# A decoder megakernel on eight cores: the low halves of one layer's weights move from GpSimd to VectorE, and its padding mask from GpSimd to TensorE

## The chip, the cores and the metric

The kernel runs on the 8 cores of one Trainium2 chip. Each core computes one of eight batch rows and reads all weights for itself; nothing is exchanged between cores. The metric is the time of one execution on the device, in microseconds, of the slowest core.

## The reference, cut to what matters

Two decoder layers on 128 tokens of width 512. The change touches the second of six sublayers (called CROSS0 in the kernel, "the second layer" in the change's words): attention of 32 heads of width 128 over a context of 128 tokens, with its own fp32 weights, a position bias for each head and a padding mask.

```python
x = _rmsnorm(hidden_states, ln_weight)
h_q = (x @ w_q.T).reshape(b, lq, H, DH)
h_k = (key_value_states @ w_k.T).reshape(b, lk, H, DH)
h_v = (key_value_states @ w_v.T).reshape(b, lk, H, DH)
score = jnp.einsum('bqhd,bkhd->bhqk', h_q, h_k) + position_bias[None]
score = jax.nn.softmax(jnp.where(m, score, -jnp.inf), axis=-1)
score = jnp.where(m, score, 0.0)
out = jnp.einsum('bhqk,bkhd->bqhd', score, h_v).reshape(b, lq, H * DH) @ w_out.T
```

Around it: quantized self-attention before it (SELFATT, weights are integer codes), then a mixture of experts, a narrow self-attention (NARROW), a second attention over the context (CROSS1) and a linear layer with adapters.

## The kernel before, in words

All large weights come as 77 blocks of 512 x 512 (1 MB of fp32, four tiles of 128 x 512 side by side), in the order that `block_order` (L75) writes out. A block passes through four engines' programs:

- SP loads its two halves (tiles 0 and 1, tiles 2 and 3) into one of 5 raw slots (`load`, L199). The slot of block n is free once the low halves of block n - 5 are made: for the first half that is the count of GpSimd's tiles, for the second VectorE's.
- ScalarE makes the high half of the numbers (fp32r, rounded) of two tiles at a time, one instruction of 128x1024 (`high`, L218, instruction L229), into one of 5 split slots.
- The low half (number minus its high half) is made by GpSimd for tiles 0 and 1, one instruction of 128x512 each (`low_gpsimd`, L232, instruction L237), and by VectorE for tiles 2 and 3, one instruction of 128x1024 (`low_vector`, L240, instruction L247). `pool_tiles` (L108) holds that share. Blocks of codes have no halves.
- TensorE waits for the whole block (`wait_ready`, L250), then multiplies with 12 matmuls of 512 columns (`product`, L126: eight at L132 with the input's high half, four at L137 with its low half).

CROSS0 has 32 blocks: q, k, v and o for each of 8 steps of 4 heads (`step_blocks`, L51). Each engine's program is one stream in a fixed order. In a step TensorE makes the projections, turns probabilities and queries (L569), attends (`attend`, L719 there) and makes the scores (`scores`, L677, L705). VectorE's program of a step (`cross_attention_step`, L1267) is: copy the keys (L1265), invert the sums and scale the probabilities (L1227, L1230, L1238), the low halves of the blocks ahead (L247), add the head's bias and mask to the scores (`row_max`, L1211, L1219) and take the row maxima (L1222), the low half of the output (L1203), copy the values (L1313). In step 3 it also picks the adapter (`choose_adapter`, L1315).

The mask: VectorE writes `pad_add` (0 or -1e30) once. For each step GpSimd adds it to the step's loaded position bias, in place (`mask_heads`, L1476, instruction L1479), between the low halves that it makes. VectorE's L1219 waits for that. In SELFATT and NARROW the causal mask is instead put into the scores' bank by one product with the identity matrix (L687), ahead of the scores.

In the norm at the entrance of CROSS0 (`norm`, L1116) VectorE centres x (L1121), makes the low halves of one block between that and the statistics, and updates x (L1164). TensorE then runs the projections q0, v1, the scores of step 0, and q1 and k2.

Of the kernel before, what the change touches and what calls it, by code (L numbers as in the profile page):

```python
# [18 lines left out]
ALU = mybir.AluOpType  # L19
# [88 lines left out]
def pool_tiles(n):  # L108

    return 0 if n in CODE_NUMBER else 2  # L110
# [3 lines left out]
POOL_LOW_BEFORE = [sum(pool_tiles(m) for m in range(n)) for n in range(BLOCKS + 1)]  # L114
SPLIT_BEFORE = [sum(m not in CODE_NUMBER for m in range(n)) for n in range(BLOCKS + 1)]
# [50 lines left out]
class WeightStream:  # L166
# [32 lines left out]
    def load(self, sp, end):  # L199

        for n in self._take("load", end):
            layer, kind, i = ORDER[n]
            for half in range(2):
                a, z = KT // 2 * half, KT // 2 * (half + 1)
                old = n - RAW_SLOTS
                if old in CODE_NUMBER:
                    sp.wait_ge(self.used, old + 1)
                elif old >= 0:
                    if pool_tiles(old) > a:
                        sp.wait_ge(self.pool_low, POOL_LOW_BEFORE[old] + min(pool_tiles(old), z))  # L210
                    if pool_tiles(old) < z:
                        sp.wait_ge(self.dve_low, SPLIT_BEFORE[old] + 1)
                to = self.raw_tiles(n, a, z)
                if n in CODE_NUMBER:
                    to = to.bitcast(I32)
                sp.dma_start(to, self.dram[layer, kind][i, :, a * TILE:z * TILE]).then_inc(self.loaded[n % RAW_SLOTS][half], 16)
# [23 lines left out]
    def low_vector(self, dve, end):  # L240

        for n in self._take("dve", end):
            if n in CODE_NUMBER:
                continue
            a = pool_tiles(n)
            dve.wait_ge(self.high_done, 2 * SPLIT_BEFORE[n] + 2)
            dve.tensor_tensor(self.split_tiles(n, LO, a, KT), self.raw_tiles(n, a, KT),  # L247
                              as_f32(self.split_tiles(n, HI, a, KT)), ALU.subtract).then_inc(self.dve_low, 1)

    def wait_ready(self, pe, n):  # L250
        pe.wait_ge(self.pool_low, POOL_LOW_BEFORE[n + 1])
        pe.wait_ge(self.dve_low, SPLIT_BEFORE[n + 1])

# [7 lines left out]
def decoder(nc, a, out):  # L261
    with ExitStack() as ctx:
# [45 lines left out]
        pad_add = sb("pad_add", [128, S])  # L308
# [105 lines left out]
        mask_ready, head_mask_ready = sem("mask_ready"), sem("head_mask_ready")  # L414
# [140 lines left out]
        def _(pe):  # L555
# [52 lines left out]
            def project(task, between=nothing):  # L608
# [16 lines left out]
                stream.wait_ready(pe, n)  # L625
# [6 lines left out]
                def each(part, kt):  # L632
                    if part == HI:
                        broadcast_between(n, kt)
                    if fresh and part == HI:
# [9 lines left out]
            def output(layer, s, between):  # L645
# [14 lines left out]
                stream.wait_ready(pe, n)  # L660

                def each(part, h):
                    for half, heads in parts(layer, s):
# [13 lines left out]
            def scores(layer, s):  # L677
                bank = score_bank(layer, s)
                masks = layer in (SELFATT, NARROW)
                if layer == NARROW and s >= 3:  # L680
                    pe.wait_ge(exped, at(layer, s - 3))
                if masks:
                    if (layer, s) == (SELFATT, 0):
                        pe.wait_ge(causal_ready, 2)
                    if layer == NARROW and s <= 1:
                        pe.wait_ge(kv1_ready, 3 + s)
                    pe.matmul(bank, identR[:], causal4[:].rearrange("p h k -> p (h k)"), start=True, stop=False,  # L687
                              skip_group_check=True)
# [395 lines left out]
        def _(dve):  # L1084
# [126 lines left out]
            def row_max(layer, s):  # L1211
                for part, heads in parts(layer, s):
# [254 lines left out]
        def _(pool):  # L1467
# [56 lines left out]
            pool.wait_ge(mask_ready, 1)  # L1524
            mask_heads(0)
            low((CROSS0, "k", 1))
            for s in range(STEPS + 1):
                for task in step_blocks(CROSS0, s):
                    low(task)
                if s + 1 < STEPS:  # L1530
                    mask_heads(s + 1)
# [145 lines left out]
```

## Time and profile before

| what | us |
| --- | --- |
| median of the runs shown | 430.31 |
| their lowest and highest | 427.24, 430.39 |
| the profiled execution, on the device | 431.3 |
| its span, first to last instruction of the slowest core (core 4) | 429.7 |
| spans of its eight cores | 419.3 to 429.7 |

The profile is that of one execution. "Granted clock" is the share of its full clock that TensorE was allowed; "releaser" is what ended an engine's idle time. In the views PE is TensorE, PEld its weight loads, DVE VectorE, ACT ScalarE, POOL GpSimd, SPq the queue of SP.

### The profile page before, as it was taken

The page shows a single profiled execution, that of the slowest core. Times are in us where ns is not written, and L with a number is a line of the kernel's source. Part 1 is how long each engine was busy: PE and PEld are TensorE (multiplying, and loading weights), DVE is VectorE, ACT ScalarE, POOL GpSimd, SP SyncE. Part 2 cuts the span into 40 slices and gives each one's busy share as a digit, 9 for nine tenths or more (in the row PEclk, how much of TensorE's full clock was granted, in tenths as well). Part 3 has the DMA queues.
Part 4 walks back from the last instruction along what each step waited for, and adds up shares of the span by engine and source line. Part 5 has one row for each costly group of instructions (what it writes and reads, how often), then busy time and mean ns, then how long its engine had stood idle before and what let it go on. Part 6 is the DMA issues. An engine that isn't in the chain of part 4 may idle for free.

```text
span 429.7 us, 6373 instructions; the slowest of 8 cores (419.3 to 429.7 us)
## 1 busy us (share of the span) xinstructions
PE 394.4 (92%) x1686; PEld 286.2 (67%) x1686; DVE 295.6 (69%) x409; ACT 241.5 (56%) x541; POOL 214.9 (50%) x151
## 2 busy tenths in 40 slices
PE   2899999999999597999699999898999989999996
PEld 2355554555566376878588887676678777888764
DVE  2688565765544988999998979555794457668733
ACT  4013433344666676986777778256562366778630
POOL 0012111110436799999989988444800186555401
PEclk9899999999999988999888888778887788889999
DMA  6989886554887999989999998754465048893000
GB/s 198 283 252 249 186 275 193 193 173 135 238 252 230 259 306 278 339 230 249 336 301 307 301 254 256 211 149 87 109 202 140 3 138 191 260 212 83 0 2 24
DMA packets 26738, 86.82 MB, mean 202 GB/s; under 512 B 4128, under 2 KB 4896, under 8 KB 26704
## 3 DMA queue, kind: packets, MB, share of 16 engines
q1 hardware_dynamic: 26704, 86.42, 70.6%
q8 instruction: 15, 0.25, 0.2%
q14 instruction: 19, 0.16, 0.1%
HBM read 86.14 MB, written 0.26 MB: 201 GB/s over the span
## 4 chain that ended last, share of the span: by engine, by line
PE 70%; DVE 15%; issue 6%; DMA 4%; SPq 1%; ACT 1%; POOL 1%; DVEq 0%; ACTq 0%; POOLq 0%
PE proj_bank L132 13%; PE proj_bank L137 7%; PE y_bank L132 7%; PE proj_bank L148 6%; PE y_bank L148 6%; PE score_bank L705 5%; DVE weights_split L247 5%; PE y_bank L137 4%; PE turn_bank L569 4%; DMA weights_raw<-weights_k 4%; PE outT_bank L727 3%; PE probsT_bank L569 3%; PE outT_bank L719 2%; PE outT_bank L724 2%; PE proj_bank L564 2%
## 5 line engine op out<-in xcount | busy, mean ns | idle before, releaser
L237 POOL TENSOR_TENSOR weights_split<-weights_raw,weights_split 128x512 fp32r<-128x512 f32 x114 | 178.1, 1591 | 55.2 <-ACT weights_split L229 55.2
L229 ACT ACTIVATE weights_split<-weights_raw 128x1024 fp32r<-128x1024 f32 x114 | 115.7, 1052 | 26.0 <-PE y_bank L137 12.0
L247 DVE TENSOR_TENSOR weights_split<-weights_raw,weights_split 128x1024 fp32r<-128x1024 f32 x57 | 106.6, 1886 | 12.7 <-ACT weights_split L229 10.7
L1474 POOL TENSOR_TENSOR q_tok<-direct,crossed 128x512 f32<-128x512 f32 x9 | 12.3, 1370 | 72.2 <-DVE crossed L1180 71.7
L132 PE MATMUL proj_bank<-weights_split,contextT 128*128 128x512 f32 x160 | 45.0, 423 | 3.0 <-DVE weights_split L247 3.0
L148 PE MATMUL y_bank<-weights_raw,v_step 128*128 128x512 f32 x88 | 45.0, 610 | 0.0
L132 PE MATMUL proj_bank<-weights_split,xT 128*128 128x512 f32 x144 | 40.9, 430 | 1.7 <-DVE weights_split L247 1.5
L132 PE MATMUL y_bank<-weights_split,outT 128*128 128x512 f32 x144 | 39.2, 418 | 0.3 <-ACT outT L929 0.2
L132 PEld LDWEIGHTS proj_bank<-weights_split,contextT 128*128 128x128 f32 x160 | 31.5, 202 | 10.6 <-issue 4.5
L920 ACT ACTIVATE probs<-score_bank,neg_max 128x128 f32<-128x128 f32 x74 | 26.2, 368 | 14.9 <-DVE neg_max L1222 14.9
L132 PEld LDWEIGHTS y_bank<-weights_split,outT 128*128 128x128 f32 x144 | 29.2, 205 | 7.3 <-issue 1.2
L132 PEld LDWEIGHTS proj_bank<-weights_split,xT 128*128 128x128 f32 x144 | 28.2, 207 | 7.5 <-issue 2.7
L148 PE MATMUL proj_bank<-weights_raw,v_step 128*128 128x512 f32 x64 | 32.6, 591 | 0.0
L1222 DVE TENSOR_REDUCE neg_max<-score_bank 128x4 f32<-128x512 f32 (+1 forms) x19 | 12.8, 676 | 28.5 <-PE score_bank L705 26.1
L911 ACT ACTIVATE probsT<-probsT_bank 128x512 f32<-128x512 f32 (+1 forms) x24 | 13.9, 579 | 32.5 <-PE probsT_bank L569 32.2
L1492 POOL TENSOR_TENSOR factor<-var_eps,minus_half 128x1 f32<-128x1 f32 x5 | 2.8, 551 | 53.3 <-DVE var_eps L1153 53.1
L564 PE MATMUL proj_bank<-scales,row_choice 128*128 128x512 f32 x33 | 19.3, 586 | 10.4 <-DVE scales L1338 7.6
L1101 DVE SCALAR_TENSOR_TENSOR weights_raw<-weights_raw,proj_bank 128x512 f32<-128x512 int32 x33 | 22.6, 684 | 8.2 <-DMA weights_raw<-weights_q 4.0
L1101 DVE SCALAR_TENSOR_TENSOR weights_raw<-weights_raw,turn_bank 128x512 f32<-128x512 int32 x33 | 22.6, 684 | 5.7 <-PE turn_bank L564 5.5
L564 PE MATMUL turn_bank<-scales,row_choice 128*128 128x512 f32 x33 | 24.2, 735 | 0.1
L137 PE MATMUL proj_bank<-weights_split,contextT 128*128 128x512 f32 x80 | 24.1, 427 | 0.0
L137 PE MATMUL y_bank<-weights_split,outT 128*128 128x512 f32 x72 | 23.8, 458 | 0.0
(215 smaller groups left out, 687.7 us busy)
## 6 DMA issues: line engine op xcount, KB each, us to landing
weights_raw<-weights_q SPq DMA_DIRECT2D x50, 512.0 KB, 7.7
weights_raw<-weights_o SPq DMA_DIRECT2D x50, 512.0 KB, 7.1
weights_raw<-weights_k SPq DMA_DIRECT2D x24, 512.0 KB, 8.3
weights_raw<-weights_v SPq DMA_DIRECT2D x24, 512.0 KB, 8.5
head_mask<-in_position_bias SPq DMA_DIRECT2D x8, 256.0 KB, 7.9
weights_raw<-weights_moe_a SPq DMA_DIRECT2D x2, 512.0 KB, 6.5
weights_raw<-weights_moe_b SPq DMA_DIRECT2D x2, 512.0 KB, 7.2
weights_raw<-weights_ffn_w SPq DMA_DIRECT2D x2, 512.0 KB, 5.9
```

The lines of the kernel that those rows point to most:

```text
L132: pe.matmul(out, stationary(HI, kt), moving(part, kt), start=first and kt == 0 and part == HI, stop=False, skip_group_check=True)
L137: done = pe.matmul(out, stationary(LO, kt), moving(HI, kt), start=False, stop=last and kt == KT - 1, skip_group_check=True)
L148: done = pe.matmul(out, stationary(kt), moving(kt), start=first and kt == 0, stop=last and kt == KT - 1, skip_group_check=True)
L229: act.activation(self.split_tiles(n, HI, half * h, half * (h + 1)), self.raw_tiles(n, half * h, half * (h + 1)), ACT.Copy).then_inc(self.h ...
L237: pool.tensor_tensor(self.split_tiles(n, LO, t, t + 1), self.raw_tiles(n, t, t + 1), as_f32(self.split_tiles(n, HI, t, t + 1)), ALU.subtra ...
L247: dve.tensor_tensor(self.split_tiles(n, LO, a, KT), self.raw_tiles(n, a, KT), as_f32(self.split_tiles(n, HI, a, KT)), ALU.subtract).then_i ...
L564: pe.matmul(bcast_bank(r), row_choice[:, row:row + 1].broadcast_to([128, 128]), scales[:, r // SCALE_ROWS, :], start=True, stop=True).then ...
L569: last = pe.transpose(bank[:, h * 128:(h + 1) * 128], tok[:, h * 128:(h + 1) * 128], ident[:])
L705: last = pe.matmul(bank[:, h * 128:(h + 1) * 128], qT[:, h, :], keys, start=not masks, stop=True, skip_group_check=True)
L911: act.activation(probsT[:, cols_of(heads)], turned_probs(layer, s, part)[0][:, cols_of(heads)], ACT.Copy)\
L920: last = act.activation(probs_slot(layer, s)[:, h * S:(h + 1) * S], src[:, h * S:(h + 1) * S], ACT.Exp, bias=neg_max[:, slot(layer, s), h: ...
L1101: dve.scalar_tensor_tensor(raw, raw.bitcast(I32), 8.0, bcast_bank(r), ALU.subtract, ALU.mult)\
```

## The change

- `pool_tiles`: for blocks of CROSS0 GpSimd makes the low half of tile 0 only; elsewhere it stays at two tiles.
- `low_vector`: VectorE makes the rest in one instruction for each half block. In CROSS0 that is tile 1 (128x512) and tiles 2 and 3 (128x1024); elsewhere still one instruction.
- SP's release of a raw slot and TensorE's waits count these parts. TensorE's wait for a block is parted: for the first half ahead of tile 0, for the second ahead of tile 2 (`whole_block` still waits for both at its start).
- `mask_heads` is gone. `pad_add` is fp32r, and `scores` puts it into the bank of CROSS0's scores with an identity product (in the last step two products of two heads each), after which the score matmuls add to it. L1219 adds the bias alone and waits for its DMA.

```diff
 def pool_tiles(n):
-    return 0 if n in CODE_NUMBER else 2
+    if n in CODE_NUMBER:
+        return 0
+    return 1 if ORDER[n][0] == CROSS0 else 2
+def vector_parts(n):
+    half = KT // 2
+    return [(max(pool_tiles(n), half * h), half * (h + 1)) for h in range(2)
+            if n not in CODE_NUMBER and pool_tiles(n) < half * (h + 1)]
...
                     if pool_tiles(old) < z:
-                        sp.wait_ge(self.dve_low, SPLIT_BEFORE[old] + 1)
+                        sp.wait_ge(self.dve_low, self.vector_done(old, half))
...
-            a = pool_tiles(n)
-            dve.wait_ge(self.high_done, 2 * SPLIT_BEFORE[n] + 2)
-            dve.tensor_tensor(self.split_tiles(n, LO, a, KT), self.raw_tiles(n, a, KT),
-                              as_f32(self.split_tiles(n, HI, a, KT)), ALU.subtract).then_inc(self.dve_low, 1)
+            for a, z in vector_parts(n):
+                dve.wait_ge(self.high_done, 2 * SPLIT_BEFORE[n] + z // 2)
+                dve.tensor_tensor(self.split_tiles(n, LO, a, z), self.raw_tiles(n, a, z),
+                                  as_f32(self.split_tiles(n, HI, a, z)), ALU.subtract).then_inc(self.dve_low, 1)
+    def vector_done(self, n, half):
+        return DVE_LOW_BEFORE[n + 1] - (half == 0 and len(vector_parts(n)) == 2)
+    def wait_half_ready(self, pe, n, half):
+        a, z = KT // 2 * half, KT // 2 * (half + 1)
+        if pool_tiles(n) > a:
+            pe.wait_ge(self.pool_low, POOL_LOW_BEFORE[n] + min(pool_tiles(n), z))
+        if pool_tiles(n) < z:
+            pe.wait_ge(self.dve_low, self.vector_done(n, half))
...
-                stream.wait_ready(pe, n)
...
+                    if part == HI and kt % 2 == 0:
+                        stream.wait_half_ready(pe, n, kt // 2)
...
-                masks = layer in (SELFATT, NARROW)
+                masks = layer != CROSS1
...
+                    if (layer, s) == (CROSS0, 0):
+                        pe.wait_ge(mask_ready, 1)
+                    for part, heads in parts(layer, s):
+                        added = pad_add[:].unsqueeze(1).broadcast_to([128, len(heads), S]) if layer == CROSS0 else causal4[:]
+                        pe.matmul(heads4(score_bank(layer, s, part))[:, heads.start:heads.stop], identR[:], added,
+                                  start=True, stop=False, skip_group_check=True)
...
-                        dve.wait_ge(head_mask_ready, s + 1)
+                        dve.wait_ge(head_bias_loaded[s % 3], 16 * (s // 3 + 1))
...
-            def mask_heads(s):
-                pool.wait_ge(head_bias_loaded[s % 3], 16 * (s // 3 + 1))
-                pool.tensor_tensor(head_mask[:, s % 3], head_mask[:, s % 3],
-                                   pad_add[:].unsqueeze(1).broadcast_to([128, G, S]), ALU.add)\
-                    .then_inc(head_mask_ready, 1)
```

## Rows read from the trace of the kernel before

**Rows 1.** Spans and mean granted clock, three of the eight cores.
```profile
core 0: 421.5 us, clock 0.968
core 2: 427.8 us, clock 0.914
core 4: 429.7 us, clock 0.906
```

**Rows 2.** Busy time by stretch, core 0, then 4: PE, PEld, DVE, ACT, POOL, clock, DMA.
```profile
229.00:245.00 16.00, 16.00 (x89) 13.59 (x88) 15.69 (x13) 13.62 (x24) 16.00 (x10) 1.00 0.94 307
...
229.00:245.00 16.00, 16.00 (x76) 13.74 (x75) 13.73 (x13) 12.01 (x22) 15.59 (x10) 0.81 0.99 299
```

**Rows 3.** Timeline of PE, core 4: attend of steps 0, 3, 4, 5.
```profile
164.96 2.05 PE L719 MATMUL outT_bank<-probsT,v_step 128*128 128x128 f32 x8 [0.32 <-ACT probsT L911]
...
214.92 1.36 PE L719 MATMUL outT_bank<-probsT,v_step 128*128 128x128 f32 x8
230.74 1.24 PE L719 MATMUL outT_bank<-probsT,v_step 128*128 128x128 f32 x8
247.06 1.24 PE L719 MATMUL outT_bank<-probsT,v_step 128*128 128x128 f32 x8
```

**Rows 4.** Timeline of PE, core 0: attend of steps 4 and 5.
```profile
227.85 1.05 PE L719 MATMUL outT_bank<-probsT,v_step 128*128 128x128 f32 x8
242.11 1.05 PE L719 MATMUL outT_bank<-probsT,v_step 128*128 128x128 f32 x8
```

**Rows 5.** Timeline of DVE, core 4, with GpSimd at work and without.
```profile
204.91 1.26 DVE L1318 CAST starts_f<-starts_i 128x4 f32<-128x4 int32 x1
...
233.22 0.69 DVE L1219 TENSOR_TENSOR masked_scores<-score_bank,head_mask 128x512 f32<-128x512 f32 x1 [0.95 <-PE score_bank L705]
...
239.49 1.66 DVE L1238 TENSOR_TENSOR probs<-probs,inv_sum 128x512 f32<-128x512 f32 x1
241.07 6.76 DVE L247 TENSOR_TENSOR weights_split<-weights_raw,weights_split 128x1024 fp32r<-128x1024 f32 x3
...
317.98 1.22 DVE L247 TENSOR_TENSOR weights_split<-weights_raw,weights_split 128x1024 fp32r<-128x1024 f32 x1
...
351.33 0.69 DVE L1238 TENSOR_TENSOR probs<-probs,inv_sum 128x512 f32<-128x512 f32 x1
```

**Rows 6.** GpSimd: core 0's low halves of a step; core 4's mask (least, median, most).
```profile
225.48 14.45 POOL L237 TENSOR_TENSOR weights_split<-weights_raw,weights_split 128x512 fp32r<-128x512 f32 x8
...
L1479 POOL TENSOR_TENSOR head_mask<-head_mask,pad_add x8: 1280/1738/2263, 147.9 to 256.8; 128x512 f32<-128x512 f32 x8
```

**Rows 7.** Timeline, core 4: the entrance of CROSS0 on DVE, PE and ACT.
```profile
138.02 2.35 DVE L1121 SCALAR_TENSOR_TENSOR centered<-row_sum,x_stream 128x256 f32<-128x256 f32 x2
140.29 2.29 DVE L247 TENSOR_TENSOR weights_split<-weights_raw,weights_split 128x1024 fp32r<-128x1024 f32 x1
...
146.99 2.03 DVE L247 TENSOR_TENSOR weights_split<-weights_raw,weights_split 128x1024 fp32r<-128x1024 f32 x1 [0.17 <-DVE x_stream L1164]
...
142.83 2.06 PE L132 MATMUL proj_bank<-weights_split,xT 128*128 128x512 f32 x8 [1.47 <-DVE weights_split L247]
...
149.16 2.49 PE L132 MATMUL proj_bank<-weights_split,contextT 128*128 128x512 f32 x8 [3.00 <-DVE weights_split L247]
...
163.50 0.63 PE L569 MATMUL probsT_bank<-ident,probs 128*128 128x128 f32 x4 [2.39 <-DVE probs L1238]
...
149.75 1.06 ACT L229 ACTIVATE weights_split<-weights_raw 128x1024 fp32r<-128x1024 f32 x1 [0.86 <-DMA weights_raw<-weights_v]
```

**Rows 8.** Timeline of PE, core 4: the longest wait inside CROSS0.
```profile
211.79 0.77 PE L569 MATMUL probsT_bank<-ident,probs 128*128 128x128 f32 x4 [3.61 <-DVE probs L1238]
```

**Rows 9.** Chain that ended last, core 4: an identity product; eight matmuls at clock 0.81.
```profile
120.92 0.23 PE score_bank L687
...
236.72 2.10 PE proj_bank L132 x8
```

**Rows 10.** Timeline of POOL, core 4, at the last step of CROSS0.
```profile
267.47 2.50 POOL L237 TENSOR_TENSOR weights_split<-weights_raw,weights_split 128x512 fp32r<-128x512 f32 x2 [2.02 <-ACT weights_split L229]
```

More of the change, by code:

```diff
@@ L108, in pool_tiles @@
 def pool_tiles(n):
-    return 0 if n in CODE_NUMBER else 2
+    if n in CODE_NUMBER:
+        return 0
+    return 1 if ORDER[n][0] == CROSS0 else 2
 POOL_TILES = [(n, t) for n in range(BLOCKS) for t in range(pool_tiles(n))]
 POOL_LOW_BEFORE = [sum(pool_tiles(m) for m in range(n)) for n in range(BLOCKS + 1)]
+def vector_parts(n):
+    half = KT // 2
+    return [(max(pool_tiles(n), half * h), half * (h + 1)) for h in range(2)
+            if n not in CODE_NUMBER and pool_tiles(n) < half * (h + 1)]
+DVE_LOW_BEFORE = [sum(len(vector_parts(m)) for m in range(n)) for n in range(BLOCKS + 1)]
 SPLIT_BEFORE = [sum(m not in CODE_NUMBER for m in range(n)) for n in range(BLOCKS + 1)]
@@ L242, in low_vector @@
         for n in self._take("dve", end):
-            if n in CODE_NUMBER:
-                continue
-            a = pool_tiles(n)
-            dve.wait_ge(self.high_done, 2 * SPLIT_BEFORE[n] + 2)
-            dve.tensor_tensor(self.split_tiles(n, LO, a, KT), self.raw_tiles(n, a, KT),
-                              as_f32(self.split_tiles(n, HI, a, KT)), ALU.subtract).then_inc(self.dve_low, 1)
+            for a, z in vector_parts(n):
[10 more added lines that the diff above has]
+            pe.wait_ge(self.dve_low, self.vector_done(n, half))
     def wait_ready(self, pe, n):
-        pe.wait_ge(self.pool_low, POOL_LOW_BEFORE[n + 1])
-        pe.wait_ge(self.dve_low, SPLIT_BEFORE[n + 1])
+        for half in range(2):
+            self.wait_half_ready(pe, n, half)
     def wait_dequantized(self, pe, n, t):
@@ L307, in decoder @@
         mask_bytes = sb("mask_bytes", [128, S], U8)
-        pad_add = sb("pad_add", [128, S])
+        pad_add = sb("pad_add", [128, S], F32R)
         row_any = sb("row_any", [128, 1])
@@ L413, in decoder @@
         small_high, small_ready = sem("small_high"), sem("small_ready")
-        mask_ready, head_mask_ready = sem("mask_ready"), sem("head_mask_ready")
+        mask_ready = sem("mask_ready")
         causal_ready = sem("causal_ready")
@@ L659, in output @@
                     return
-                stream.wait_ready(pe, n)
                 def each(part, h):
+                    if part == HI and h % 2 == 0:
+                        stream.wait_half_ready(pe, n, h // 2)
                     for half, heads in parts(layer, s):
@@ L686, in scores @@
                         pe.wait_ge(kv1_ready, 3 + s)
-                    pe.matmul(bank, identR[:], causal4[:].rearrange("p h k -> p (h k)"), start=True, stop=False,
-                              skip_group_check=True)
+                    if (layer, s) == (CROSS0, 0):
[4 more added lines that the diff above has]
+                                  start=True, stop=False, skip_group_check=True)
                 if layer == NARROW:
@@ L1523, in _ @@
             low((SELFATT, "o", STEPS - 1), hold=2)
-            pool.wait_ge(mask_ready, 1)
-            mask_heads(0)
             low((CROSS0, "k", 1))
@@ L1529, in _ @@
                     low(task)
-                if s + 1 < STEPS:
-                    mask_heads(s + 1)
             norm(NORM_OF["moe"])
```

## The prediction

> **What bounds the kernel now.** I read the table of cores first, because the metric is the slowest core. Cores with much the same program differ by 8 us, and they differ in TensorE's granted clock: 0.968 on core 0, 0.906 on core 4 [rows 1]. So there are two kinds of core, and the change has to be judged on both. The busy time by stretch shows them in the middle of CROSS0 [rows 2]. On core 4 the clock is 0.81 and PE is busy all 16 us while VectorE has 2.3 us to spare: PE is the bound. On core 0 the clock is 1.00, and GpSimd is busy all 16 us and VectorE 15.69. PE is shown full there too, but the ends of its matmuls are modelled, and it passes more of them (89 against 76). DMA is close behind on both, at 0.94 and 0.99 of its engines' time and about 300 GB/s.
>
> The attend matmuls mark the steps. On core 4 a step at clock 0.81 takes 247.06 - 230.74 = 16.3 us [rows 3], on core 0 at full clock 242.11 - 227.85 = 14.3 us [rows 4]. PE's own work at full clock would be 0.81 x 16.3 = 13.2 us.
>
> Why VectorE and GpSimd are slow is in the timeline of VectorE [rows 5]. An L247 takes 1.22 us when GpSimd does nothing, and 6.76 / 3 = 2.25 us each beside it. L1238 goes from 0.69 to 1.66 us. A cast of 128x4 numbers, which can't be long by itself, takes 1.26 us. So an instruction that is hit pays some 1.0 us whatever its size: it waits for GpSimd's instruction to end. L1219, which reads PSUM, takes 0.69 us beside a working GpSimd and pays nothing. GpSimd pays the other way round: 14.45 / 8 = 1.81 us for a tile [rows 6] where the least for the same shape is 1.28 (the mask's least, in the same group).
>
> Waits of PE that the change can reach, on core 4: 1.47 us and 3.00 us for L247 and 2.39 us for the probabilities at the entrance [rows 7], and 3.61 us for the probabilities at the end of step 3 [rows 8].
>
> **The change part by part.** *GpSimd.* A step loses four tiles and the mask: before 14.45 + 1.74 = 16.2 us, after 4 x 1.28 = 5.1 us alone, some 7 us with waits. It is no bound any more. What hid the mask before was nothing on full-clock cores, where GpSimd was full.
>
> *VectorE.* It gains a 128x512 for each block, 0.69 us alone, of which some 0.08 overlaps the next, so I take 0.6 [rows 5]. In a step the four L247 and L1238 before were 4 x 2.25 + 1.66 = 10.7 us. Alone the new ones are 4 x (0.6 + 1.2) + 0.7 = 7.9 us. To that come hits. There are now nine instructions that can be hit where there were five, but only four tiles of GpSimd to hit them, and a tile can delay one instruction by about 1.0 us: 0 to 4 us. So 7.9 to 11.9 against 10.7, a change of -2.8 to +1.2 us in a step. I take 2.5 hits, 10.4: a little better than before. At clock 0.81 VectorE had over 2 us to spare, so even the upper end changes nothing there. In step 3, three small instructions of the adapter's choice are also hit less.
>
> A rule speaks against this part. The Trainium skill, "SBUF — State Buffer", in its notes on the shared port pair, says that a VectorE instruction with two SBUF inputs and a GpSimd instruction exclude each other for a whole instruction; whoever is second is fully blocked. By it, cutting VectorE's work into more instructions is more occasions to queue, and one hit may cost a whole GpSimd tile. With the trace's 1.28 us for a tile the sum's upper end would be 7.9 + 5.1 = 13.0 instead of 11.9 us. The trace's 1.0 us decides for my sum.
>
> *TensorE.* One identity product in each step. The same product at L687 took 0.23 us in the chain; at clock 0.81 eight matmuls of that width take 2.10 us, so 0.26 us [rows 9]. On a PE-bound core all of it is on the path. The first one falls into a wait for qT and is hidden. Bounds: 0 if PE waits anyway, 0.5 (twice the product) if its weight load stands beside it uncovered. The parted waits put one more wait into each CROSS0 block. The q0 product, which already has a wait at its middle, took 2.06 us for its eight [rows 7], no longer than eight others: I take 0, and at most 0.05 x 32 = 1.6 us, an estimate from the excess of 2.49 over 2.06 in the same group shared by eight matmuls. Blocks of later layers wait as often as before: 0.
>
> *What is moved.* VectorE's first part waits for the first half's high, the second for the second's, where it waited for both: behind it stand keys, probabilities and the next maxima, and none waits for more than before. SP's first-half slots now wait for VectorE too, but never later than the second half already did. L1219 waits for the bias DMA alone. The tail: after 262 us the blocks ahead are those of the next layers, which keep two GpSimd tiles, and the pair at 267.47 [rows 10] that delays the last probabilities stays. I take 0 there.
>
> *The entrance* [rows 7]. GpSimd holds three tiles here (k1, q0, v1) instead of six. The centring still meets v1's tile and wins 0.35 us; the L247 for q0 goes from 2.29 to 1.8, ending 0.8 us earlier; the update of x still meets a tile. The low half for v1 then begins at 146.0; its first part ends at 146.7, and PE may begin v1 there instead of at 149.16: -2.4 us. What is late next is a DMA: v2's first half lands at 149.75, ScalarE makes its high half before it copies the queries, so the scores of step 0 come near 151.5 instead of 154.0. VectorE must then still make q2's low half, which hangs on the next landings; a part of the gain is lost. I take -2.0 us at attend 0; bounds -3 (all kept) and -0.5 (the landings take it).
>
> *Steps 1 to 3*, attend 0 to attend 3: 214.92 - 164.96 = 50.0 us on core 4 [rows 3], at full clock for the most part and with the wait of [rows 8] in them. If the clock is 1.0 afterwards, DMA or VectorE sets the pace: four blocks and a bias, 4 x 1.05 + 0.26 = 4.46 MB, at 307 GB/s [rows 2] are 14.5 us, so 43.5 us, -6.5. If the clock is 0.81, it is 3 x (16.3 + 0.26) = 49.7 us, -0.3. PE will have fewer gaps, and cores with fewer gaps were the ones with the low clock; so nearer to the low end, -1.5.
>
> *Steps 4 to 7* on core 4, now wholly at 0.81: step 4 took 230.74 - 214.92 = 15.8 us because a part of it had full clock, and becomes 16.6 (+0.7); three more products, +0.8. Sum +1.5.
>
> **The sum**, on the profiled execution: -2.0 - 1.5 + 1.5 = -2.0 us, 431.3 to 429.3 on the device. Its span is 429.7, 1.6 us less than its device time, and that stays. It lies 1.0 us over the median of the runs shown, so against that median: 430.3 - 2.0 = 428.3. Core 2, at 0.81 throughout, has less to win in steps 1 to 3 and no step 4 to lose: it stays under core 4.
>
> **Rivals.** *(a) The cores keep their full clock through steps 1 to 3.* For: core 0 kept it through a pace of 14.3 us. Against: it kept it while GpSimd held PE back. Then -2.0 - 6.5 + 0.8, near -7.5: 423 us.
>
> *(b) The lock turns against VectorE: slower.* The mechanism is the nine short instructions at L247 and L1238, and its place is every step. With all four tiles hitting, a VectorE step is 3.95 us of work that isn't hit (five like L1219 and two small ones) plus 11.9 to 13.0: 15.9 to 17.0 us. It decides once it passes PE's 16.6 us, and in the entrance, where VectorE has no slack: each block's low half there then costs 0.6 more than I took, four of them 2.4 us. With 0.4 x 7 us over the steps: 428.3 + 2.4 + 2.8 = 433.5, near +3. For: GpSimd now waits for VectorE's instructions too and may take the port between its two parts. Against: GpSimd has half the work and its tiles end early.
>
> *(c) Only the added product counts.* PE-bound cores gain nothing at the entrance since the landings take it, and pay 8 x 0.26 = 2.1 us: 431.5 or so.
>
> *(d) The change does what it says but GpSimd's relief reaches only cores that don't set the time* is the low end of the main case: 430 us.
>
> **How the numbers follow.** Main case with (d) 0.55, (a) 0.25, (b) 0.10, (c) 0.10. The main case's own range is 426 to 431. The range 422.5 to 432.5 takes in (a), (c) and a part of (b). About 1% (4.3 us) is what a measurement of this kernel can tell from no change. Faster by more than that (under 426.0): (a) and the main case's favourable edge, 0.30. Slower by more (over 434.6): a part of (b), 0.08. Within: 0.62.
>
> **What would show it.** GpSimd's busy share in 150 to 260 us falls from full to under a half; L247 has 128x1024 near 1.3 to 1.9 us and a 128x512 of 0.7 to 1.7 us; PE's wait for L247 before v1 (3.00 us) is under 1 us; the wait of 3.61 us is under 1.5; steps at clock 0.81 take 16.6 us. The prediction is wrong if steps at 0.81 grow beyond 16.9 (product or waits dearer), if PE waits for L247 inside the steps, or if full clock holds on the slowest core.

## The result, and the profile after

The changed kernel takes 425.16 us (median of 5 runs, 420.71 to 440.61) against 430.11 us before (5 runs on the same chip): ratio 0.985, 95% interval 0.980 to 0.990. Measured again on another chip it is 423.81 us and 0.984 (0.978 to 0.989). I had forecast 428.3 us and had 0.62 on "within 1%"; it is 1.5% faster. Medians are over all runs, ratios leave disturbed runs such as the 440.61 us out, so a ratio can differ from the quotient of the medians.

The table of cores after, to set beside [rows 1]:

```profile
core 0: 417.7 us, clock 0.966
...
core 5: 421.8 us, clock 0.941
...
core 7: 422.4 us, clock 0.954
```

The profiled execution took 423.96 us. The first thing to see is that no core is at 0.91, where six of eight were. So a part of the difference between these two executions comes with the clock, and I come back to how much.

The page's busy time by engine, and two of its costliest groups (count, busy time and mean, then the idle time before them):

```profile
PE 386.2 (91%) x1695; PEld 276.7 (65%) x1695; DVE 302.8 (72%) x441; ACT 239.7 (57%) x541; POOL 143.2 (34%) x111
...
L249 POOL TENSOR_TENSOR weights_split<-weights_raw,weights_split 128x512 fp32r<-128x512 f32 x82 | 120.8, 1487 | 119.7 <-ACT weights_split L241 119.5
L257 DVE TENSOR_TENSOR weights_split<-weights_raw,weights_split 128x512 fp32r<-128x512 f32 (+1 forms) x89 | 123.3, 1424 | 10.9 <-ACT weights_split L241 8.9
```

GpSimd was at 214.9 us and 151 instructions; it is at 143.2 and 111 (L237 is now L249, L247 is L257). VectorE went from 295.6 to 302.8 us.

The busy time by stretch in the middle of CROSS0, cores 0 and 7, to set beside [rows 2]:

```profile
229.00:245.00 16.00, 15.82 (x86) 13.06 (x85) 15.58 (x17) 11.79 (x21) 7.93 (x5) 1.00 0.97 292
```

```profile
229.00:245.00 16.00, 15.81 (x88) 13.18 (x87) 15.69 (x17) 12.89 (x24) 7.61 (x6) 1.00 0.99 309
```

GpSimd is half empty, VectorE has 15.58 and 15.69 of 16 us, and DMA is at 0.97 and 0.99. The bound has moved to VectorE, with DMA right behind.

PE's timeline on core 7, with what it waited for, to set beside [rows 3, 7, 8]:

```profile
145.96 1.17 PE L144 MATMUL proj_bank<-weights_split,contextT 128*128 128x512 f32 x4 [1.67 <-DVE weights_split L257]
148.20 2.04 PE L144 MATMUL proj_bank<-weights_split,contextT 128*128 128x512 f32 x4 [1.07 <-DVE weights_split L257]
...
162.74 0.63 PE L590 MATMUL probsT_bank<-ident,probs 128*128 128x128 f32 x4 [2.09 <-DVE probs L1265]
...
210.08 0.63 PE L590 MATMUL probsT_bank<-ident,probs 128*128 128x128 f32 x4 [1.12 <-DVE probs L1265]
...
227.88 1.13 PE L746 MATMUL outT_bank<-probsT,v_step 128*128 128x128 f32 x8 [0.87 <-ACT probsT L938]
...
242.79 1.13 PE L746 MATMUL outT_bank<-probsT,v_step 128*128 128x128 f32 x8 [0.19 <-ACT probsT L938]
```

v1 now starts by halves (x4 twice), but its two waits together are 2.74 us where one of 3.00 was. The 3.61 us is down to 1.12. The step between the last two lines is 14.91 us.

**Where the time went.** From the starts of the attend matmuls (L719, now L746) and of the first update of the residual ahead of CROSS0 I worked out four stretches for each core. Medians over the cores of one kernel, in us, parted by mean granted clock (high: above 0.935). The rows below the third are experiments of the next section:

| kernel | cores | entrance | attend 0 to 3 | 3 to 5 | 5 to 7 |
|---|---|---|---|---|---|
| before | 2 high | 26.5 | 50.0 | 29.3 | 27.3 |
| before | 6 low | 27.1 | 50.1 | 32.6 | 25.5 |
| after | 8 high | 26.0 | 47.6 | 30.9 | 24.9 |
| share alone, whole waits, mask on GpSimd (e5) | 8 high | 28.9 | 48.5 | 31.8 | 26.1 |
| mask product and halves, no share (e6) | 8 high | 27.3 | 48.2 | 30.8 | 23.9 |
| product beside GpSimd's mask (e10) | 8 high | 28.4 | 50.0 | 29.5 | 27.0 |
| GpSimd's additions go nowhere (e13) | 8 high | 27.1 | 50.0 | 29.8 | 26.3 |
| GpSimd without CROSS0 tiles (e4) | 4 high | 24.8 | 46.5 | 29.2 | 24.9 |
| GpSimd without CROSS0 tiles (e4) | 4 low | 24.8 | 51.2 | 33.2 | 24.0 |

One pair of entries should have stopped me before: attend 0 to 3 took 50 us on all cores before, whatever their clock for the rest. The busy time by stretch of the kernel before over that stretch, cores 0 and 4, and core 2, which had the low clock already there, shows why:

```profile
163.00:213.00 50.00, 45.70 (x228) 38.32 (x229) 46.25 (x42) 39.06 (x67) 50.00 (x29) 0.94 0.94 293
```

```profile
163.00:213.00 50.00, 45.09 (x232) 37.69 (x232) 46.35 (x42) 38.87 (x66) 50.00 (x30) 0.96 0.96 289
```

```profile
163.00:213.00 50.00, 48.33 (x224) 41.29 (x224) 44.82 (x41) 38.08 (x65) 50.00 (x30) 0.83 0.97 292
```

GpSimd is busy 50.00 of 50.00 us on all three, while core 4's clock there is 0.96 and its PE has 5 us to spare. On core 2, at 0.83, PE is busy 48.33 us: there PE and GpSimd stand at nearly the same height, and that both kinds of core take 50 us is a coincidence. With GpSimd empty (e4 in the table) cores at high clock take 46.5 us, those at low clock 51.2. So GpSimd was the bound of this stretch on cores 0, 1, 4 and 5, whose clock there was 0.93 to 0.96; on the other four, at 0.82 to 0.84, its relief alone wins nothing. The same view after, core 0, over 164 to 211 us, most of its attend 0 to 3 (162.3 to 208.6):

```profile
164.00:211.00 47.00, 45.39 (x243) 37.73 (x242) 44.72 (x53) 38.77 (x67) 22.32 (x14) 1.00 0.98 305
```

How GpSimd holds the others back is in the DMA queue's own waits in 163 to 213 us (total us, times, longest), core 0, before and after:

```profile
SPq L210 <- POOL weights_split L237: 27.6, 11, 5.2
SPq L212 <- DVE weights_split L247: 5.0, 3, 3.6
```

```profile
SPq L224 <- DVE weights_split L257: 18.8, 14, 3.8
...
SPq L222 <- POOL weights_split L249: 2.8, 2, 2.0
```

The queue that fetches weights stood 27.6 us waiting for GpSimd to free a buffer, and 2.8 us after (17.1 and 3.2 us on core 4). What it waits for now is VectorE. Its waits in sum are hardly shorter, 37.0 us before and 35.4 after on core 0, since those for VectorE's masked scores, ahead of the biases, grew from 1.9 to 10.2 us. What changed is which engine holds it.

### The profile page after: what moved, and what is told of

The parts are those of the page before. It is cut to its first block, busy times and chain, and to the rows that moved or that the text cites. A ratio compares the mean times of both kernels' runs of the same rounds, so it can differ in the third digit from the quotient of the medians.

```text
span 422.4 us, 6439 instructions; the slowest of 8 cores (417.3 to 422.4 us)
## 1 busy us (share of the span) xinstructions
PE 386.2 (91%) x1695; PEld 276.7 (65%) x1695; DVE 302.8 (72%) x441; ACT 239.7 (57%) x541; POOL 143.2 (34%) x111
## 4 chain that ended last, share of the span: by engine, by line
PE 64%; DVE 18%; issue 8%; DMA 5%; ACT 3%; DVEq 1%; SPq 0%; POOL 0%; ACTq 0%; POOLq 0%
PE proj_bank L144 10%; PE y_bank L160 7%; DVE weights_split L257 7%; PE y_bank L144 6%; PE proj_bank L149 6%; PE proj_bank L160 5%; PE score_bank L732 4%; PE y_bank L149 3%; PE turn_bank L590 3%; PE outT_bank L754 3%; DMA weights_raw<-weights_o 3%; PE probsT_bank L590 3%; DMA weights_raw<-weights_k 2%; PE proj_bank L585 2%; PE outT_bank L751 1%
## 5 line engine op out<-in xcount | busy, mean ns | idle before, releaser
L249 POOL TENSOR_TENSOR weights_split<-weights_raw,weights_split 128x512 fp32r<-128x512 f32 x82 | 120.8, 1487 | 119.7 <-ACT weights_split L241 119.5
L257 DVE TENSOR_TENSOR weights_split<-weights_raw,weights_split 128x512 fp32r<-128x512 f32 (+1 forms) x89 | 123.3, 1424 | 10.9 <-ACT weights_split L241 8.9
L144 PE MATMUL proj_bank<-weights_split,contextT 128*128 128x512 f32 x160 | 44.4, 416 | 2.9 <-DVE weights_split L257 2.7
L144 PE MATMUL proj_bank<-weights_split,xT 128*128 128x512 f32 x144 | 39.7, 420 | 1.3 <-DVE v_all L1356 1.0
L144 PEld LDWEIGHTS proj_bank<-weights_split,contextT 128*128 128x128 f32 x160 | 30.3, 196 | 11.5 <-issue 5.5
L144 PE MATMUL y_bank<-weights_split,outT 128*128 128x512 f32 x144 | 37.4, 402 | 0.2 <-ACT outT L956 0.2
L947 ACT ACTIVATE probs<-score_bank,neg_max 128x128 f32<-128x128 f32 x74 | 26.3, 369 | 14.6 <-DVE neg_max L1249 14.5
L160 PE MATMUL proj_bank<-weights_raw,v_step 128*128 128x512 f32 x64 | 32.6, 592 | 0.0
L144 PEld LDWEIGHTS y_bank<-weights_split,outT 128*128 128x128 f32 x144 | 27.4, 193 | 7.2 <-issue 0.8
L144 PEld LDWEIGHTS proj_bank<-weights_split,xT 128*128 128x128 f32 x144 | 27.2, 199 | 7.2 <-issue 2.2
L585 PE MATMUL turn_bank<-scales,row_choice 128*128 128x512 f32 x33 | 24.9, 753 | 0.0
L160 PEld LDWEIGHTS y_bank<-weights_raw,v_step 128*128 128x128 f32 x88 | 16.6, 196 | 11.6 <-issue 10.4
L149 PE MATMUL proj_bank<-weights_split,contextT 128*128 128x512 f32 x80 | 23.3, 415 | 0.0
L947 ACT ACTIVATE probs<-masked_scores,neg_max 128x128 f32<-128x128 f32 x32 | 12.6, 394 | 18.2 <-DVE neg_max L1249 18.2
```

Source lines behind the costliest of these rows:

```text
L144: pe.matmul(out, stationary(HI, kt), moving(part, kt), start=first and kt == 0 and part == HI, stop=False, skip_group_check=True)
L149: done = pe.matmul(out, stationary(LO, kt), moving(HI, kt), start=False, stop=last and kt == KT - 1, skip_group_check=True)
L160: done = pe.matmul(out, stationary(kt), moving(kt), start=first and kt == 0, stop=last and kt == KT - 1, skip_group_check=True)
L249: pool.tensor_tensor(self.split_tiles(n, LO, t, t + 1), self.raw_tiles(n, t, t + 1), as_f32(self.split_tiles(n, HI, t, t + 1)), ALU.subtra ...
L257: dve.tensor_tensor(self.split_tiles(n, LO, a, z), self.raw_tiles(n, a, z), as_f32(self.split_tiles(n, HI, a, z)), ALU.subtract).then_inc( ...
L585: pe.matmul(bcast_bank(r), row_choice[:, row:row + 1].broadcast_to([128, 128]), scales[:, r // SCALE_ROWS, :], start=True, stop=True).then ...
```

## The experiments

The change has three parts: the share (GpSimd one tile, VectorE three, in two parts), the mask (an identity product on PE, none on GpSimd), and the waits by halves on PE. The first three experiments do each alone. Ratios are against the kernel before on the same chip, with the 95% interval.

**e1: the share alone.** From before: `pool_tiles` and `vector_parts` as in the change, PE still waiting for a whole block, GpSimd still adding the mask.

```diff
-    return 0 if n in CODE_NUMBER else 2
+    return 1 if ORDER[n][0] == CROSS0 else 2
```

> Only the share moves: GpSimd makes one tile of a CROSS0 block and VectorE three in two instructions; the mask stays on GpSimd (L1479 again) and TensorE waits for whole blocks. Theory (lock): what pays is that fewer GpSimd instructions hit VectorE's. GpSimd then holds 5 instructions in a step where the change has 4 and before had 9, so most of the gain is here: ratio 0.985 to 0.992. Rival (clock): the gain is the higher granted clock of the changed kernel and comes from a lighter TensorE program of whatever kind; then the ratio goes with the mean clock of the slow cores, and cores at 0.96 to 0.97 in both kernels have equal spans. Rival (mask): the share gives nothing, since VectorE becomes full at 15.7 of 16 us: ratio 1.00.

431.61 us, ratio 1.002 (0.998 to 1.005): nothing. One side effect of the edit had to be looked at. `hold=2` at the entrance counts GpSimd's tiles, and with one for a block it means two blocks, so the first mask goes ahead of v1's tile. GpSimd, then PE, on core 4:

```profile
142.40 1.29 POOL L1500 TENSOR_TENSOR head_mask<-head_mask,pad_add 128x512 f32<-128x512 f32 x1
143.65 3.39 POOL L249 TENSOR_TENSOR weights_split<-weights_raw,weights_split 128x512 fp32r<-128x512 f32 x2
```

```profile
148.27 3.75 PE L144 MATMUL proj_bank<-weights_split,contextT 128*128 128x512 f32 x8 [4.67 <-DVE weights_split L257]
```

PE's wait before v1 grew to 4.67 us. I took that for the price of this order, and repeated the experiment with the old one.

**e5: the share with `hold=1`.**

```diff
-            low((SELFATT, "o", STEPS - 1), hold=2)
+            low((SELFATT, "o", STEPS - 1), hold=1)
```

> The share alone as in the first experiment, but GpSimd holds back one tile instead of two ahead of its first mask instruction, so that v1's tile is made first, as before the change. Theory (order): the entrance of 29 to 31 us there came from v1's tile standing behind the mask; now it is 25.5 to 26.5 us and cores at full clock end at 420 to 421 us, ratio 0.990 to 0.997. Rival (the share is worth nothing even so): entrance 26.5 to 27.7 us as before, cores at full clock at 422 to 424 us, ratio 1.00.

430.14 us, 1.001 (0.997 to 1.004). The order was not the price: v1's tile now comes first, the entrance still takes 28.9 us (I had expected 25.5 to 26.5), and PE still waits 3.08 to 4.68 us before v1, against 1.75 to 3.00 in the kernel before. On core 0, VectorE and PE:

```profile
143.59 3.71 DVE L257 TENSOR_TENSOR weights_split<-weights_raw,weights_split 128x512 fp32r<-128x512 f32 x2 [0.17 <-DVE x_stream L1185]
```

```profile
147.45 3.75 PE L144 MATMUL proj_bank<-weights_split,contextT 128*128 128x512 f32 x8 [4.40 <-DVE weights_split L257]
```

VectorE makes v1's low half in two instructions, 3.71 us together where one took 2.03 to 2.04 before, and PE waits for both. In the changed kernel the half waits let PE begin between them.

The share alone is worth nothing, and not for want of relief of GpSimd. In the table attend 0 to 3 does gain 1.5 us (50.0 to 48.5), but the entrance and attend 3 to 5 lose 2.4 and 2.5. The busy time by stretch, core 0:

```profile
229.00:245.00 16.00, 14.94 (x78) 11.88 (x76) 15.69 (x17) 11.96 (x22) 8.87 (x6) 1.00 0.94 275
```

and two lines of VectorE's timeline on that core:

```profile
237.90 1.82 DVE L257 TENSOR_TENSOR weights_split<-weights_raw,weights_split 128x512 fp32r<-128x512 f32 x2
...
241.05 1.68 DVE L1259 TENSOR_TENSOR probs<-probs,inv_sum 128x512 f32<-128x512 f32 x1
```

GpSimd is at 8.87 of 16 us, and now VectorE at 15.69 paces PE, which is down to 14.94. The probabilities' scaling is still hit by a mask instruction (1.68 us, against 0.69 after the whole change). GpSimd's row for it on that core:

```profile
240.89 1.29 POOL L1500 TENSOR_TENSOR head_mask<-head_mask,pad_add 128x512 f32<-128x512 f32 x1
```

It ends at 242.18, and the scaling, begun at 241.05, ends 0.55 us later, at 242.73.

**e2: the mask alone.** Product on PE as in the change, `mask_heads` gone from GpSimd, two tiles for each engine, whole waits.

> Only the mask moves to TensorE by the identity product; GpSimd keeps two tiles of a block. Theory (lock): GpSimd goes from 9 to 8 instructions in a step and is still full; PE gains 0.23 to 0.26 us a step: ratio 0.996 to 1.003. Rival (mask): the mask on GpSimd was what made it the bound, and its loss gives the whole gain: ratio 0.985 to 0.990, with GpSimd under 14 us busy of 16 in 229 to 245 us.

427.97 us, 0.981 (0.971 to 0.991). The ratio rests on two of six runs, which scatter from 420.35 to 454.74 us, so the cores' spans are the better witness: those at high clock have a mean of 415.9 us (22 readings) against 422.9 in the kernel before on this chip (74), those at 0.90 to 0.93 of 424.6 (18) against 428.0 (102). This part alone has the whole gain, on both kinds of core.

**e3: the halves alone.** Only PE's waits, and SP's that go with them.

```diff
-                stream.wait_ready(pe, n)
...
+                    if part == HI and kt % 2 == 0:
+                        stream.wait_half_ready(pe, n, kt // 2)
```

> Only TensorE's waits are parted by half blocks; share and mask as before. PE waited for a block's low halves only at the entrance (1.47 and 3.00 us). Theory: the second half is the one made last by VectorE, and GpSimd's two tiles are done before it, so the q0 and v1 products may begin up to 1 us earlier but end at the same time or 0.5 us earlier: ratio 0.998 to 1.001. Rival: the parted waits alone win the 3 us at the entrance: ratio 0.993.

430.16 us, 0.998 (0.995 to 1.001): nothing to be measured.

**e6: the change without the share** (mask and halves), and **e7: the changed kernel again**, on the chip of e5.

```diff
-    return 1 if ORDER[n][0] == CROSS0 else 2
+    return 2
```

> The change without its share: mask by the identity product and half waits, GpSimd keeps two tiles. Theory (the mask carries the gain): as the mask alone, cores at full clock at 415 to 417 us and cores at 0.91 at 424 to 425, ratio 0.978 to 0.988; steps at full clock of 14.5 us against 15.4 of the changed kernel, since VectorE does not carry the extra tile; and more cores with the low clock than in the changed kernel. Rival (both parts are needed): ratio 0.990 to 1.000.

> The changed kernel unaltered, on the chip and beside the runs of the others. Theory: ratio 0.980 to 0.990 as measured before, with cores at full clock near 419 us and most cores (some 85 of 100) at full clock. Rival (the high clock belonged to the chip or the hour of its first measurement): 40 to 60 of 100 cores at full clock, ratio 0.990 to 0.995.

e6 424.33 us, 0.985 (0.980 to 0.991); e7 423.81 us, 0.984 (0.978 to 0.989). They can't be told apart; neither can their cores at high clock (418.8 and 418.9 us in the mean), where I had expected 415 to 417 for e6. The busy time of e6 in 229 to 245 us, core 0:

```profile
229.00:245.00 16.00, 14.25 (x76) 11.76 (x75) 10.84 (x12) 12.28 (x21) 14.15 (x10) 1.00 0.99 316
```

On this core no compute engine is full: VectorE 10.84, GpSimd 14.15, PE 14.25, and DMA 0.99. Over the eight cores VectorE has 10.84 to 15.58, GpSimd 12.02 to 15.44 and DMA 0.96 to 1.00. With the mask gone GpSimd has slack on all of them and the transfers look like the next bound, which no run here tested; the share then only moves load between two engines of which neither decides.

**e9 and e10: what the mask is worth, from both sides.** e9 takes it from GpSimd and puts it nowhere: the padding mask of CROSS0 is left out of the computation. e10 adds the product on PE and leaves GpSimd's mask where it was, so that it is added twice.

```diff
-                if s + 1 < STEPS:
-                    mask_heads(s + 1)
```

> The kernel before with no padding mask in the second layer at all (neither GpSimd's eight instructions nor an identity product): this leaves a part of the computation out. It tells what GpSimd's relief is worth without TensorE's price. Theory (GpSimd's eight mask instructions cost their own time, since GpSimd is full and each one hits a VectorE instruction): ratio 0.980 to 0.987, the same gain as the change or 0 to 2 us more. Rival (the identity product itself helps, for example by holding PE's granted clock up): ratio 0.993 or more.

> The kernel before with the identity product added while GpSimd keeps its mask instructions, so the mask is added twice. It prices the product alone. Theory: 8 x 0.26 us on cores bound by TensorE at clock 0.81, nothing on the others: ratio 1.000 to 1.005, full-clock cores unchanged. Rival (the product helps): ratio under 0.995.

e9 423.30 us, 0.980 (0.974 to 0.986); e10 429.42 us, 0.997 (0.994 to 1.001). The gain is that of taking eight instructions from GpSimd; the eight products cost nothing measurable. In e10 GpSimd is as full as before, core 0:

```profile
229.00:245.00 16.00, 16.00 (x85) 13.46 (x85) 15.68 (x14) 12.58 (x22) 16.00 (x10) 1.00 0.98 277
```

**e13: load or chain?** The mask on GpSimd could hurt in two ways: by its load, or because VectorE's masked scores wait for it behind the tiles in GpSimd's queue. So GpSimd kept eight additions of the same size at the same places, on a buffer that nobody reads until the fourth layer, and the product on PE did the masking.

```diff
-                        dve.wait_ge(head_mask_ready, s + 1)
+                        dve.wait_ge(head_bias_loaded[s % 3], 16 * (s // 3 + 1))
...
-                pool.tensor_tensor(head_mask[:, s % 3], head_mask[:, s % 3],
+                pool.tensor_tensor(heads4(crossed[:]), heads4(crossed[:]),
```

> The mask is added by the identity product, and GpSimd still makes eight additions of a 128x512 at the places where it made the mask, on the buffer crossed, which nobody reads before the fourth layer: VectorE waits for the bias's DMA alone, as in the changed kernel, and GpSimd carries the load of the kernel before. Theory A (the load: GpSimd is the bound up to attend 3, and its tiles release the slots of the weights late): as the kernel before, ratio 0.99 to 1.00, attend 0 to 3 in 49 to 50 us on cores at full clock, GpSimd without idle time there. Theory B (the chain: the masked scores wait for the mask behind the tiles in GpSimd's queue): the gain of the change comes in full, ratio 0.98 to 0.985, attend 0 to 3 in 46 to 48 us.

426.38 us against 427.18, 0.998 (0.995 to 1.001): it is the load. The gain is gone although nobody waits for the additions. The additions both fill GpSimd and hit VectorE, as the mask did; which of the two costs more no run here separates. Busy time by stretch and the DMA queue's waits in 163 to 213 us, core 0, are those of the kernel before:

```profile
163.00:213.00 50.00, 46.61 (x235) 39.32 (x236) 45.72 (x42) 38.93 (x67) 50.00 (x29) 0.95 0.97 294
```

```profile
SPq L210 <- POOL weights_split L237: 27.5, 11, 5.2
```

The chain had a small part of its own. In the last step of the kernel before, core 0, VectorE did wait for the mask:

```profile
258.84 0.42 DVE L1219 TENSOR_TENSOR masked_scores<-score_bank,head_mask 128x256 f32<-128x256 f32 x1 [1.25 <-POOL head_mask L1479]
```

In e13 that wait is gone, and attend 5 to 7 is 26.3 us where it was 27.3, and 27.0 in e10 with the same load and the same product: some 1 us, too little for the ratio to show.

**e4, e12 and e11: other shares.** e4, repeated as e12, gives GpSimd no CROSS0 tile at all and VectorE two 128x1024 for each block; e11 keeps one tile on GpSimd and makes VectorE's three in one instruction of 128x1536.

```diff
-    return 1 if ORDER[n][0] == CROSS0 else 2
+    return 0 if ORDER[n][0] == CROSS0 else 2
```

> The change, with GpSimd's last tile of a CROSS0 block given to VectorE too: two instructions of 128x1024 for a block, none on GpSimd. Theory (lock, hits cost 1.0 us whatever the size): VectorE's step is 3.95 us unhit, 8 x 1.14 + 0.7 = 9.8 us of the others, together 13.8 us with no hit at all, against 15.5 in the changed kernel: faster than the change, ratio to before 0.975 to 0.985, steps at 14.2 to 14.5 us where DMA (14.5) or PE (13.5) is next. Rival (work): VectorE is full because of the work it holds, so more work makes it slower than the change: ratio 0.99 to 1.01, steps of 16 us.

> The kernel of the fourth experiment again, on a chip and beside runs of its own: GpSimd makes no low half in the second layer. Theory: no hits at all in the steps, so cores at full clock end 8 to 9 us under those of before and 3 us under the changed kernel's; ratio to before 0.975 to 0.983. Rival (the next bound, DMA at over 300 GB/s or the low clock, takes it): ratio 0.983 to 0.988, as the change.

> The change with VectorE's three tiles of a CROSS0 block in one instruction of 128x1536 instead of 128x512 and 128x1024: 9 VectorE instructions that can be hit in a step become 5. Theory (a hit is caused by a GpSimd tile, and there are four of those either way): steps shorter by 0 to 0.6 us (four instruction starts), the entrance longer by up to 1 us since TensorE's first half waits for all three tiles: ratio to before 0.980 to 0.988, as the change. Rival (every VectorE instruction pays when it starts): 4 us less in a step, VectorE no bound, ratio 0.97.

e4 425.38 us, 0.982 (0.973 to 0.990); e12 425.77, 0.988 (0.982 to 0.994); e11 425.03, 0.980 (0.973 to 0.987). All as the change. Their cores at high clock are faster (e12's span 411.5 in the median against 418.4 after; over all its runs 413.7 in the mean, against 416.5 in e9 on the same chip), but the cores at low clock, at 421 to 425 us in e12, set the time. e4 also shows the step at 0.81 with the added product, core 7:

```profile
211.82 1.24 PE L746 MATMUL outT_bank<-probsT,v_step 128*128 128x128 f32 x8
228.41 1.24 PE L746 MATMUL outT_bank<-probsT,v_step 128*128 128x128 f32 x8
244.99 1.24 PE L746 MATMUL outT_bank<-probsT,v_step 128*128 128x128 f32 x8
```

244.99 - 228.41 = 16.6 us. No version beat the changed kernel by what a measurement can tell.

## Why the prediction was right and wrong

The forecast was a gain of 2 us; the medians show 5, inside the range and on the side that had 0.30. It got the sign and the mechanism's outline; that the time fell inside the range is in part luck, since several terms are wrong and their errors partly cancel (the entrance 1.5 us too good, the tail 2.4 us too bad).

**"It is no bound any more": right.** GpSimd's share fell from full to under a half, VectorE came to 15.69 of 16 us.

**What bounds the kernel: right for cores at low clock, not followed for the others.** I read the busy time in 229 to 245 us, and knew that core 4 had nearly full clock in attend 0 to 3, but didn't ask what set its 50.0 us. It was GpSimd, busy all of them. "Steps 1 to 3, -1.5" was a guess between two ends, PE at 0.81 (49.7 us) and DMA at full clock (43.5 us), and GpSimd, the bound that was in force, was in neither. The runs show -2.4 (50.0 to 47.6) on cores at high clock, and 46.3 us, not 43.5, on core 0, which had full clock all through. For cores at low clock the end with PE was right: 51.2 us in e4. e13 shows that it is GpSimd's load: at unchanged load the 50.0 us stay.

**The mask: priced right, not followed.** I had its 1.74 us a step and that nothing hid it on full-clock cores. In the sum it stands only as part of GpSimd's load, together with the four tiles, as if both were relief of one kind. They aren't: four tiles move to an engine that was itself at 15.69 of 16, so what GpSimd gains VectorE loses (e5, 1.001); the mask moves to PE, where it costs nothing measurable (e10) and relieves both sides of the lock.

**VectorE, 10.4 us a step for the low halves and the probabilities: too low by less than 1 us.** The hits can be counted in the timeline of VectorE after, core 7, in a step whose four blocks are all CROSS0's:

```profile
218.05 0.69 DVE L1249 TENSOR_REDUCE neg_max<-masked_scores 128x4 f32<-128x512 f32 x1
...
219.85 1.82 DVE L257 TENSOR_TENSOR weights_split<-weights_raw,weights_split 128x512 fp32r<-128x512 f32 x2
...
223.03 0.69 DVE L1265 TENSOR_TENSOR probs<-probs,inv_sum 128x512 f32<-128x512 f32 x1
223.64 8.64 DVE L257 TENSOR_TENSOR weights_split<-weights_raw,weights_split 128x512 fp32r<-128x512 f32 x6
...
232.98 0.69 DVE L1249 TENSOR_REDUCE neg_max<-masked_scores 128x4 f32<-128x512 f32 x1
```

1.82 + 0.69 + 8.64 = 11.2 us, in a step of 232.98 - 218.05 = 14.9 us. Alone they would be 7.9, so three hits of 1.1 us where I took 2.5 of 1.0: the mechanism was right and its size nearly. With 15.69 of 16 us VectorE is full on a full-clock core. Attend 3 to 5 became longer there, 29.3 to 30.9 us, and I had no term for that. Rival (b) had a mechanism for it, with the threshold at PE's 16.6 us, but at full clock the threshold is PE's 13.2 us and DMA's 14.5 us. That it is this mechanism isn't shown: e6 took 30.8 us too, without the extra tile for VectorE and with DMA at 0.99, while e4, with no GpSimd tile of CROSS0 to hit them, took 29.2. The Trainium skill's rule ("SBUF — State Buffer", the shared port pair), that whoever is second is blocked for the whole instruction, agrees with the rows of e5 above: the scaling that begins beside GpSimd's instruction ends after it, in 1.68 us instead of 0.69. What such a hit costs is 1.0 to 1.1 us, though, and not the 1.28 us of a whole tile that I had reckoned from the rule.

**The added product, 0.26 us a step: right where PE is the bound** (16.6 us a step at 0.81, as forecast), and of less weight than in the sum (0.8 us), since e10 costs nothing that can be measured and e2 and e9 can't be told apart.

**"The tail: I take 0": wrong.** Attend 5 to 7 gave 2.4 us on high-clock cores (27.3 to 24.9). I looked at the pair of tiles at 267.47 alone, and not at the mask of the last step, at 256.47 on core 0, for which VectorE waited 1.25 us, nor at the backlog in front of it. The pair of [rows 10] did stay, as I said; GpSimd's timeline after, core 7:

```profile
263.34 2.51 POOL L249 TENSOR_TENSOR weights_split<-weights_raw,weights_split 128x512 fp32r<-128x512 f32 x2 [1.86 <-ACT weights_split L241]
```

**Entrance -2.0: too much.** It came to -0.5 in the median (26.5 to 26.0), my bound for landings that take it, but most of it was never won at v1. The entrance begins, on core 4 before and core 7 after, at

```profile
137.22 0.69 DVE L1114 SCALAR_TENSOR_TENSOR x_stream<-y_bank,x_stream 128x512 f32<-128x512 f32 x1 [1.58 <-PE y_bank L148]
```

```profile
136.33 0.69 DVE L1141 SCALAR_TENSOR_TENSOR x_stream<-y_bank,x_stream 128x512 f32<-128x512 f32 x1 [1.35 <-PE y_bank L160]
```

v1's first half began 145.96 - 136.33 = 9.6 us later, as worked out (146.7 - 137.22 = 9.5). But its second half began at 148.20, 11.9 us later, and the whole block had begun 149.16 - 137.22 = 11.9 us later before. The step that failed is that PE could run v1 through once its first part is there: VectorE's second instruction was hit too, and PE waited 1.67 and 1.07 us, not under 1 us.

**"Steps 4 to 7, +1.5": didn't come** in this profile, since no core stayed at 0.81; where one does (e4), attend 3 to 5 is 33.2 us against 32.6 before, +0.6. The sign of that part was right for such cores.

**How much is clock?** Between the two profiled executions, slowest core to slowest core, the span fell by 7.3 us, but only 3.7 us of it lie between the start of the entrance and attend 7; in a later stage that neither share nor mask touches 2.9 us come with the clock (0.79 there before, 0.96 after). So "full clock holds on the slowest core", which I had named as what would make me wrong, did happen. It isn't the cause of the gain: on the chip of e7 nine in ten core readings of the kernel before had the high clock too (mean span of those 424.4 us), and e7's, all of them high, have 418.9 us, 5.5 less. The four stretches of the table add up to 133.1 us before and 129.4 after on such cores, so 3.7 of the 5.5 us lie there; where the rest lies one profiled execution of each doesn't show. Whether the change also makes the high clock more frequent is open. With the same kernel before it was 4 in 10 readings on one chip and 9 in 10 on another. On the chip of e9 it was 66 of 152 before, and more in every version run there, also in e10, which wins nothing: 60 of 96 in e10, 42 of 48 in e9, 38 of 48 in e11, 32 of 48 in e12. A version that makes VectorE clear a spare buffer three times a step, so that PE idles (e8), found no room in SBUF and gave no time.

So rival (a) named the outcome on the slowest core, but put 6.5 us of it into steps 1 to 3, which gave 2.4; (c) and (d) fell; (b)'s hits were there on full-clock cores, three a step, but the kernel didn't get slower.

## What to carry to other kernels

A bound belongs to a stretch: before a sum is made on it, check the busy time of every engine in each stretch that has a term, and compare cores at different clocks. That a stretch takes the same time at either clock doesn't yet name its bound: here GpSimd set it on one kind of core and PE on the other, and only a run without GpSimd's load parted them. Where two engines exclude each other, moving a part of the work from one to the other was worth nothing with one of them near full on either side (e5). Moving all of it ended the hits and made cores at high clock faster (413.7 us in e12 against 416.5 in e9), but not the slowest ones. Work that leaves the pair for a third engine with cover pays, and a small instruction can then be worth more than four large ones. An engine that frees buffers holds back the transfers, and PE's waits don't name it; the DMA queue's waits do.

## What I had not expected of the hardware

The granted clock differs between pairs of cores of one die: in the kernel before, cores 0 and 1 had a mean of 0.97, cores 2 and 3 of 0.91. The low clock costs a core of the kernel before some 5 us: on the chip of e2, those above 0.935 had a mean span of 422.9 us, those at 0.90 to 0.93 one of 428.0. In e4, on the same chip, it is 9 us (414.3 and 423.1). What the clock costs depends on what else holds the core back. The same kernel's median was 427.18 us on the chip of e13, where 102 of 104 core readings were high, and 429.79 to 431.47 us on three others. And GpSimd's addition of a 128x512 takes 1.26 to 2.28 us. Most of its times in the kernel before and in e13 lie near 1.28, 1.74 or 2.27; the ends, in e13 on core 0:

```profile
164.75 1.28 POOL L1485 TENSOR_TENSOR crossed<-crossed,pad_add 128x512 f32<-128x512 f32 x1
...
175.92 2.28 POOL L1485 TENSOR_TENSOR crossed<-crossed,pad_add 128x512 f32<-128x512 f32 x1
```

The 1.00 us between them is about what a hit costs VectorE in [rows 5]; I take it for the same lock seen from the other side, which no run here took apart.
